# Softmax denominators of an attention block: running sums on two engines replaced by ones-products on TensorE

## The chip, the cores and the metric

One Trainium2 chip, all 8 cores, each running the same program on its own share of the queries. There is no exchange between the cores. The metric is device time in microseconds of the slowest core, from one launch. Engines are named PE (TensorE), DVE (VectorE), ACT (ScalarE), POOL (GpSimd) and SP (SyncE, which here only issues DMAs).

## The reference, cut to what matters

An adaLN block: modulation, layer norm, causal attention with 32 query heads over 8 key/value heads, an output projection, then layer norm and a routed linear layer. The part that the change touches is the softmax inside the attention:

```
Q = apply_rope((X @ Wq).reshape(Bs, Ts, H, dh))        # H = 32, dh = 32, Ts = 2048, Bs = 2
K = apply_rope((X @ Wk).reshape(Bs, Ts, Hkv, dh))      # Hkv = 8, G = H // Hkv = 4
V = (X @ Wv).reshape(Bs, Ts, Hkv, dh)
scores = einsum('bkgtd,bksd->bkgts', Qh, Kh) / sqrt(dh)
scores = where(causal, scores, -inf)
attn = softmax(scores, axis=-1)
out = einsum('bkgts,bksd->bkgtd', attn, Vh)
x = x + ga * (out.reshape(Bs, Ts, C) @ Wo)
```

The softmax needs, for every query, the sum of its exponentials over all keys: the denominator. The kernel divides by it after the product with V.

## The kernel before

Each core owns every fourth query of one batch (512 queries) and needs all 2048 keys. The program has three stages: projections with modulation (until about 290 us in the profiled execution), attention (300 to 710 us), then output projection and linear layer. Within attention the outer loop runs over the 8 key/value heads g; each has 4 query heads h, which share keys and values.

Attention of one g works on transposed scores: keys on partitions, queries on columns. Keys come in 16 tiles k of 128; queries in 16 units u of 32 positions by 4 heads, so 128 columns. Key tile k sees only units k to 15. A *step* is one key tile against up to 4 units: one score product of up to 512 columns (L1387, plus a mask product L1390 on the diagonal) into one of two PSUM banks, and one exponential on ACT (L881) which writes into `probs`, a ring of PB = 7 tiles. There are NS = 40 steps for each g, 320 in all, and one global order of steps n in which all engines are written out by hand. `LAST_STEP[k]` is the last step of tile k.

Around the steps:

- `max_round` (PE, L1361 with mask L1365) computes the scores of the *next* g in the other orientation, 40 rounds, into a ring of four PSUM banks; `maximum` (DVE, L1073) reduces each round to a row maximum. The maxima become the shift that the next g's scores carry as two extra rows; this runs SHIFT_LEAD = 8 steps ahead of the steps that use it and ends with a small DMA (`shift_row`).
- `products(g, k)` (PE, L1401), PV_LAG = 2 steps behind the exponentials of tile k: for each of 4 heads one matmul of the value tile (128x32) by the probabilities, fp32, units k to 15, so 512 - 32k columns, into 32 partitions of one PSUM bank. In the profile an fp32 matmul is two instructions, so such a group counts 8.
- `add_probs`: the running sum over key tiles, in `sums`. POOL adds units 0 to 12, DVE units 13 to 15 (ADD_LAG = 2 steps behind). An exponential that reuses a buffer of the ring waits for `products` and for both adders.
- `denominators(g)` (PE, L1411), DEN_LAG = 6 steps after the last step: 4 matmuls of ones (128x32) by `sums`, 512 columns, into another bank. `read_den` (ACT, L838) copies it out, `invert` (DVE, L1106) takes reciprocals in 4 pieces, `output` and `output_low` (POOL, L736, L740) scale and split the result.
- In the last g there are no rounds for a next one. Instead the first five blocks of Wo are split in high and low parts on DVE (L1116, L1124) and used in `attention_out` (PE, L1433), at steps written out in WO_STEP, and three more fill blocks follow the last step.

After attention SP waits for the last `products` to load the residual input over the value tiles and then the linear layer's weights.

Of the kernel before, what the change touches and what calls it, by code (L numbers as in the profile page):

```python
# [10 lines left out]
ALU = mybir.AluOpType  # L11
# [118 lines left out]

DVE_UNIT = 13
ADD_UNITS = {"pool": (0, DVE_UNIT), "dve": (DVE_UNIT, NT)}
NADD = {who: u1 - 1 for who, (_, u1) in ADD_UNITS.items()}

PB = 7
# [5 lines left out]
PV_LAG = 2  # L141
ADD_LAG = 2
OUTPUT_LAG = 8
LOW_AFTER = 6
OUTPUT_AFTER = 4
TAIL_TILE = 8
DEN_LAG = 6
ROUND_COST = 120
O_READ = LAST_STEP[-1] + PV_LAG + 1
DEN_READ = LAST_STEP[-1] + DEN_LAG + 1  # L150
INVERT = [DEN_READ + 1 + 2 * i for i in range(PIECES_INV)]
O_SPLIT = NS + LAST_STEP[OUTPUT_AFTER] + OUTPUT_LAG
END = (HKV - 1) * NS + DEN_READ

# [75 lines left out]
def program(nc, io, out):  # L230
# [11 lines left out]
    with ExitStack() as ctx:  # L242
# [40 lines left out]
        probs = [at(a, f"probs{i}", [P, NT, G, QU]) for i, a in enumerate((80, 88, 96, 104, 112, 120, 64))]  # L283
        sums = at(128, "sums", [P, NT, G, QU])
        ot = at(144, "ot", [P, 2, KB, TOWN], F32R)
# [111 lines left out]
        pv_done = sem("pv_done")  # L397
        added = {"pool": sem("pool_added"), "dve": sem("dve_added")}
        den_done = sem("den_done")
        den_read = sem("den_read")  # L400
# [61 lines left out]
        def split_g(i):  # L462
# [5 lines left out]
            return stage_g[i % F_STAGE][:, :], dst[:, 0, :], dst[:, 1, :]  # L468

        def add_probs(engine, eng, who, g, k):  # L470

            count = g * NADD[who] + k
            u0, u1 = ADD_UNITS[who]
            u = max(u0, k)
            eng.wait_ge(exp_done, g * NS + LAST_STEP[k] + 1)
            new = probs[(g * NT + k) % PB][:, u:u1, :, :]
            if k == 1:
                first = probs[(g * NT) % PB]
                if g:

                    eng.wait_ge(den_done, g)
                if u0 < k:
                    engine.tensor_copy(sums[:, 0:k, :, :], first[:, 0:k, :, :])  # L483
                before = first[:, u:u1, :, :]
            else:
                eng.wait_ge(added[who], count - 1)
                before = sums[:, u:u1, :, :]
            engine.tensor_tensor(sums[:, u:u1, :, :], before, new, ALU.add).then_inc(added[who], 1)  # L488

        def added_up(eng, g, k):  # L490

            for who in ADD_UNITS:
                eng.wait_ge(added[who], g * NADD[who] + min(max(k, 1), NADD[who]))

        with nc.Block() as block:
# [166 lines left out]
            def _(pool):  # L662
# [84 lines left out]
                for g in range(HKV):  # L747
                    for k in range(1, DVE_UNIT):
                        add_probs(nc.gpsimd, pool, "pool", g, k)
                        if g and k == OUTPUT_AFTER:  # L750
                            output(g - 1)
                        if g and k == LOW_AFTER:
                            output_low(g - 1)

# [11 lines left out]
            def _(act):  # L766
# [67 lines left out]
                def read_den(g):  # L834
                    act.wait_ge(den_done, g + 1)
                    if g:
                        act.wait_ge(rden_done, g)
                    nc.scalar.activation(den[:, :], den_ps, ACT.Copy).then_inc(den_read, 1)  # L838
# [5 lines left out]
                def weight_high_g(i):  # L844
                    src, hi, _ = split_g(i)
                    if i < NFP:
                        act.wait_ge(fstage_in[i % F_STAGE], 16 * (i // F_STAGE + 1))
                    else:
                        act.wait_ge(consts_in, 16 * (NCONST - 2))
                    if i < KB:  # L850

                        act.wait_ge(pv_done, HKV * NT - 4)
                        added_up(act, HKV - 1, NT - 5)
                    if i == KB:

                        act.wait_ge(pv_done, HKV * NT)
                        act.wait_ge(den_done, HKV)
# [12 lines left out]
                for n in range(ALL_STEPS):  # L870
                    g, s = divmod(n, NS)
                    if n < ALL_STEPS:
# [3 lines left out]
                        if u0 == k and tile >= PB:  # L876

                            act.wait_ge(pv_done, tile - PB + 1)
                            before, kb = divmod(tile - PB, NT)
                            added_up(act, before, kb)  # L880
                        nc.scalar.activation(probs[tile % PB][:, u0:u1, :, :].rearrange("p u h r -> p (u h r)"),  # L881
                                             s_exp[:, n % 2, 0:(u1 - u0) * P], ACT.Exp, scale=SCALE).then_inc(exp_done, 1)
                    if n >= O_READ and (n - O_READ) % NS == 0:
                        read_o((n - O_READ) // NS)
                    if n >= DEN_READ and (n - DEN_READ) % NS == 0:
                        read_den((n - DEN_READ) // NS)
                    if n >= O_SPLIT and (n - O_SPLIT) % NS == 0:
# [41 lines left out]
            def _(dve):  # L929
# [196 lines left out]
                def last_output(n):  # L1126

                    cols = slice(n * P, (n + 1) * P)
                    if n == 0:
                        dve.wait_ge(den_done, HKV)  # L1130
                        dve.wait_ge(pv_done, HKV * NT)
# [12 lines left out]
                for r in EARLY:  # L1144
                    use_ring(r)
                for n in range(ALL_STEPS + ADD_LAG):
# [130 lines left out]
            def _(pe):  # L1277
# [115 lines left out]
                def products(g, k):  # L1393
# [6 lines left out]
                    for h in range(G):  # L1400
                        ins = nc.tensor.matmul(o_ps[h * D:(h + 1) * D, k * QU:TOWN], v[:, k, g * D:(g + 1) * D],  # L1401
                                               probs[tile % PB][:, k:NT, h, :], start=k == 0, stop=k == NT - 1)
                    ins.then_inc(pv_done, 1)

                def denominators(g):

                    if g:
# [106 lines left out]
                for n in range(END):  # L1514
# [8 lines left out]
                    at_step = n - LAST_STEP[-1] - DEN_LAG  # L1523
                    if at_step >= 0 and at_step % NS == 0:
                        denominators(at_step // NS)
                    for product, wo_step in zip(WO_EARLY, WO_STEP):
# [120 lines left out]
```

## Time and profile before

| | |
|---|---|
| median of 3 runs | 839.07 us (835.34 to 844.9) |
| the profiled execution | 815.47 us |
| span of its slowest core (core 4) | 813.5 us; the 8 cores 789.6 to 813.5 us |
| PE busy on core 4 | 697.6 us (86%) |
| DVE, ACT, POOL busy | 529.4 (65%), 286.8 (35%), 320.2 us (39%) |

A span runs from a core's first to its last instruction; the profiled execution's time has 2 us more around it. PEclk is the clock that the chip granted TensorE, in shares of 2.4 GHz; only two levels appear, 1.00 (2.4 GHz) and 0.50 (1.2 GHz), and values between are mixtures over a stretch. All rows are of core 4 unless a line says otherwise.

### The profile page before, as it was taken

Reading aid. Unit: us, or ns where it says so; the run is one execution under the profiler, and the core shown is the slowest. Engines: PE = TensorE matmul, PEld = TensorE weight load, DVE = VectorE, ACT = ScalarE, POOL = GpSimd, SP = SyncE. Lnnn points to the kernel's source line nnn. Section 1 sums busy time; section 2 is a strip of 40 time slices with the busy share of each in tenths; the row PEclk is TensorE's granted clock in tenths of the full one; section 3 lists DMA queues with packets and bytes.
Section 4 is the critical chain, followed back from the end, with each engine's and each line's share of the span. In section 5 each row is a group of like instructions: output and inputs, shape, how many; then the busy total and the mean of one; then the engine's idle time right before and its main releaser. Section 6 shows DMA issues by size and latency. Waiting matters only on the chain.

```text
span 813.5 us, 10561 instructions; the slowest of 8 cores (789.6 to 813.5 us)
## 1 busy us (share of the span) xinstructions
PE 697.6 (86%) x3932; PEld 434.5 (53%) x3932; DVE 529.4 (65%) x873; ACT 286.8 (35%) x528; POOL 320.2 (39%) x197
## 2 busy tenths in 40 slices
PE   0889798698989629989989899998998969898997
PEld 0566577486867514434434354443443435586876
DVE  4229653453638618997699967859759468657533
ACT  1142350416150015553445425335334424235220
POOL 1027433212123007494393925708519338362000
PEclk9999799899999959995799758659567579898999
DMA  8878669485954620210404013031000311361001
GB/s 240 258 227 270 195 193 279 131 238 164 290 132 107 102 31 1 36 44 1 78 1 79 1 19 61 1 58 23 1 1 1 93 52 52 113 248 41 27 27 52
DMA packets 102180, 80.67 MB, mean 99 GB/s; under 512 B 58257, under 2 KB 89361, under 8 KB 101458
## 3 DMA queue, kind: packets, MB, share of 16 engines
q1 hardware_dynamic: 102130, 80.01, 35.5%
q8 instruction: 31, 0.51, 0.3%
q14 instruction: 19, 0.16, 0.1%
HBM read 69.37 MB, written 10.49 MB: 98 GB/s over the span
## 4 chain that ended last, share of the span: by engine, by line
PE 44%; DVE 25%; DMA 15%; issue 5%; POOL 4%; SPq 3%; ACT 3%; DVEq 0%; ACTq 0%; POOLq 0%
PE ps L1387 9%; DVE sums L488 9%; DVE maxp L1073 7%; PE ps L1401 7%; PE ps L1575 7%; PE ps L1361 7%; DMA stage<-in_wmod 6%; PE ps L1327 4%; PE ps L1433 2%; DMA stage_g<-in_wT 2%; DMA rope<-in_rope 2%; PE ps L1287 2%; DMA x<-in_x 2%; DMA stage<-in_wq 2%; PE ps L1306 2%
## 5 line engine op out<-in xcount | busy, mean ns | idle before, releaser
L881 ACT ACTIVATE probs<-ps 128x512 f32<-128x512 f32 (+1 forms) x320 | 165.2, 534 | 251.5 <-PE ps L1387 139.0
L1073 DVE TENSOR_REDUCE maxp<-ps 128x1 f32<-128x512 f32 (+2 forms) x320 | 179.9, 597 | 81.5 <-PE ps L1361 61.6
L488 POOL TENSOR_TENSOR sums<-sums,probs 128x1408 f32<-128x1408 f32 (+10 forms) x88 | 174.5, 1983 | 60.5 <-ACT probs L881 54.2
L1387 PE MATMUL ps<-qst,kst 98*128 98x512 f32 (+1 forms) x320 | 164.3, 522 | 24.6 <-DMA qst<-shift_row 20.2
L1361 PE MATMUL ps<-kst,qst 96*128 96x512 f32 (+2 forms) x320 | 154.9, 498 | 20.8 <-DVE maxp L1073 17.4
L1387 PEld LDWEIGHTS ps<-qst,kst 98*128 98x128 f32 x320 | 75.3, 237 | 113.8 <-ACT probs L881 66.9
L488 DVE TENSOR_TENSOR sums<-sums,probs 128x384 f32<-128x384 f32 (+1 forms) x112 | 107.9, 963 | 11.6 <-ACT probs L881 10.8
L1401 PE MATMUL ps<-probs,v 128*32 128x512 f32 (+15 forms) x1024 | 107.0, 500 | 0.0
L1361 PEld LDWEIGHTS ps<-kst,qst 96*128 96x128 f32 x320 | 77.4, 242 | 38.1 <-DVE maxp L1073 35.9
L483 POOL COPY sums<-probs 128x128 f32<-128x128 f32 x8 | 2.3, 290 | 155.5 <-ACT probs L881 155.5
L1433 PE MATMUL ps<-wo,ot 128*128 128x512 f32 x192 | 50.8, 425 | 9.8 <-DVE wo L1124 9.8
L1344 PE MATMUL ps<-wv,hT 128*128 128x256 f32 x384 | 53.4, 294 | 4.4 <-DVE xcos L999 3.8
L1287 PE MATMUL ps<-stage,silu 128*32 128x256 f32 x384 | 30.5, 443 | 30.9 <-DMA stage<-in_wmod 30.9
L688 POOL TENSOR_TENSOR hT<-hf,hT 128x512 fp32r<-128x512 f32 x20 | 25.6, 1279 | 76.4 <-ACT hT L784 76.4
L698 POOL TENSOR_TENSOR qhl<-q,qhl 128x512 fp32r<-128x512 f32 x16 | 21.2, 1324 | 82.2 <-ACT qhl L798 82.2
L1344 PEld LDWEIGHTS ps<-wv,hT 128*128 128x128 f32 x384 | 50.4, 199 | 5.6 <-DVE xcos L999 4.1
L1575 PE MATMUL ps<-w,hT_g 128*128 128x512 f32 x192 | 49.8, 417 | 1.4 <-DVE hT_g L1217 1.4
L1327 PE MATMUL ps<-hT,wq 128*128 128x512 f32 x192 | 49.3, 410 | 1.9 <-POOL hT L688 1.0
L1433 PEld LDWEIGHTS ps<-wo,ot 128*128 128x128 f32 x192 | 38.7, 205 | 20.0 <-DVE wo L1124 10.2
L798 ACT ACTIVATE qhl<-q 128x512 fp32r<-128x512 f32 x16 | 10.1, 630 | 104.3 <-DVE q L1006 104.3
L1327 PE MATMUL ps<-hT,wk 128*128 128x512 f32 x192 | 45.2, 393 | 0.6 <-POOL hT L688 0.6
L783 ACT ACTIVATE hf<-ps,mod 128x512 f32<-128x512 f32 x40 | 31.4, 785 | 35.0 <-DVE mod L956 29.1
(123 smaller groups left out, 841.9 us busy)
## 6 DMA issues: line engine op xcount, KB each, us to landing
stage<-in_wmod SPq DMA_DIRECT2D x24, 1024.0 KB, 11.9
x<-in_x SPq DMA_DIRECT2D x8, 1024.0 KB, 9.3
qst<-q_scratch SPq DMA_DIRECT2D x96, 64.0 KB, 2.7
kst<-k_scratch SPq DMA_DIRECT2D x21, 256.0 KB, 4.5
stage<-in_wq SPq DMA_DIRECT2D x4, 1024.0 KB, 13.2
q_scratch<-qhl SPq DMA_DIRECT2D x8, 512.0 KB, 4.6
k_scratch<-qhl SPq DMA_DIRECT2D x8, 512.0 KB, 3.6
stage_g<-in_wo SPq DMA_DIRECT2D x8, 512.0 KB, 4.1
```

Source lines behind the costliest of these rows:

```text
L488: engine.tensor_tensor(sums[:, u:u1, :, :], before, new, ALU.add).then_inc(added[who], 1)
L783: nc.scalar.activation(hf[:, k % 2, :], tp[:, k % 2, :], ACT.Identity, bias=a, scale=b)
L881: nc.scalar.activation(probs[tile % PB][:, u0:u1, :, :].rearrange("p u h r -> p (u h r)"), s_exp[:, n % 2, 0:(u1 - u0) * P], ACT.Exp, scal ...
L1073: nc.vector.tensor_reduce(maxp[:, g % 2, u, t0 // ROUND_TILES:t0 // ROUND_TILES + 1], s_max[:, r % RING_BUFS, 0:(t1 - t0) * P], AX.X, ALU. ...
L1287: ins = nc.tensor.matmul(mod_ps[c:c + D, :], silu[:, k, :], wm[:, k, :], start=k < 4, stop=k >= KB - 4)
L1327: ins = nc.tensor.matmul(acc[:, u % 4, :], wp, hT[n % 2][:, hs, k, :], start=(k, ws, hs) == (0, 0, 0), stop=(k, ws) == (KB - 1, 1))
L1344: ins = nc.tensor.matmul(acc[:, u % 4, 0:KV], hT[n % 2][:, hs, k, a * P:(a + 1) * P], wv[:, ws, k, :], start=(k, ws, hs) == (0, 0, 0), sto ...
L1361: ins = nc.tensor.matmul(s_max[:, r % RING_BUFS, 0:(t1 - t0) * P], qst[i][0:3 * D, u, :], kst[i][0:3 * D, t0 * P:t1 * P], start=True, stop ...
L1387: ins = nc.tensor.matmul(s_exp[:, n % 2, 0:(u1 - u0) * P], kst[i][0:3 * D + 2, k * P:(k + 1) * P], qst[i][0:3 * D + 2, u0:u1, :], start=Tr ...
L1401: ins = nc.tensor.matmul(o_ps[h * D:(h + 1) * D, k * QU:TOWN], v[:, k, g * D:(g + 1) * D], probs[tile % PB][:, k:NT, h, :], start=k == 0, ...
L1433: ins = nc.tensor.matmul(y1[n][:, c, :], ot[:, o_s, k, n * P:(n + 1) * P], wo[k][:, w_s, c * CH:(c + 1) * CH], start=k == first and (o_s, ...
L1575: ins = nc.tensor.matmul(bank, hT_g[:, n % 2, hs, k, :], wp, start=(j, hs, ws) == (0, 0, 0), stop=c0 is None and (j, hs) == (KB - 1, 1))
```

## The change

`sums`, `add_probs`, `added_up` and `denominators` are removed, with every wait on the two adders. `products(g, k)` now issues, after its four PV matmuls, four more: ones (128x32) by the same probabilities, the same columns, accumulated over k in the denominator's bank. `read_den` follows `read_o` at once (four steps earlier than before), and `invert` moves with it. POOL's `output` and `output_low` stand at the head of each g.

```
-        sums = at(128, "sums", [P, NT, G, QU])
-O_READ = LAST_STEP[-1] + PV_LAG + 1
-DEN_READ = LAST_STEP[-1] + DEN_LAG + 1
-INVERT = [DEN_READ + 1 + 2 * i for i in range(PIECES_INV)]
+INVERT = [O_READ + 1 + 2 * i for i in range(PIECES_INV)]
-END = (HKV - 1) * NS + DEN_READ
+END = ALL_STEPS + PV_LAG + 3
...
# POOL
                 for g in range(HKV):
-                    for k in range(1, DVE_UNIT):
-                        add_probs(nc.gpsimd, pool, "pool", g, k)
-                        if g and k == OUTPUT_AFTER:
-                            output(g - 1)
-                        if g and k == LOW_AFTER:
-                            output_low(g - 1)
+                    if g:
+                        output(g - 1)
+                        output_low(g - 1)
...
# ACT
                 def read_den(g):
-                    act.wait_ge(den_done, g + 1)
+                    act.wait_ge(pv_done, (g + 1) * NT)
...
                             act.wait_ge(pv_done, tile - PB + 1)
-                            before, kb = divmod(tile - PB, NT)
-                            added_up(act, before, kb)
...
                         read_o((n - O_READ) // NS)
-                    if n >= DEN_READ and (n - DEN_READ) % NS == 0:
-                        read_den((n - DEN_READ) // NS)
+                        read_den((n - O_READ) // NS)
...
# DVE
-                    for k in range(1, NT):
-                        at_step = n - LAST_STEP[k] - ADD_LAG
-                        if at_step >= 0 and at_step % NS == 0 and at_step // NS < HKV:
-                            add_probs(nc.vector, dve, "dve", at_step // NS, k)
...
# PE
                     for h in range(G):
-                        ins = nc.tensor.matmul(o_ps[h * D:(h + 1) * D, k * QU:TOWN], v[:, k, g * D:(g + 1) * D],
+                        nc.tensor.matmul(o_ps[h * D:(h + 1) * D, k * QU:TOWN], v[:, k, g * D:(g + 1) * D],
+                                         probs[tile % PB][:, k:NT, h, :], start=k == 0, stop=k == NT - 1)
+                    if k == 0 and g:
+                        pe.wait_ge(den_read, g)
+                    for h in range(G):
+                        ins = nc.tensor.matmul(den_ps[h * D:(h + 1) * D, k * QU:TOWN], ones[:, :],
                                                probs[tile % PB][:, k:NT, h, :], start=k == 0, stop=k == NT - 1)
                     ins.then_inc(pv_done, 1)
-
-                def denominators(g):
-
-                    if g:
-                        pe.wait_ge(den_read, g)
-                    added_up(pe, g, NT - 1)
-                    for h in range(G):
-                        ins = nc.tensor.matmul(den_ps[h * D:(h + 1) * D, :], ones[:, :], sums[:, :, h, :], start=True, stop=True)
-                    ins.then_inc(den_done, 1)
```

## Rows read from the trace of the kernel before

**Rows 1.** The page: the chain that ended last, by engine.
```profile
PE 44%; DVE 25%; DMA 15%; issue 5%; POOL 4%; SPq 3%; ACT 3%; DVEq 0%; ACTq 0%; POOLq 0%
```

**Rows 2.** Stretches between two `denominators`: start:end, length, busy of each engine, PEclk, DMA.
```profile
300.60:343.60 43.00, 41.91 (x263) 20.33 (x266) 38.28 (x64) 24.36 (x47) 25.35 (x13) 0.91 0.08 13
...
396.94:439.65 42.71, 37.34 (x253) 17.82 (x249) 40.77 (x62) 21.96 (x43) 27.98 (x15) 1.00 0.15 30
...
547.84:602.51 54.67, 52.05 (x253) 24.28 (x249) 41.48 (x62) 22.09 (x43) 27.69 (x15) 0.66 0.06 15
602.51:650.40 47.89, 45.08 (x229) 19.40 (x224) 33.93 (x46) 21.82 (x43) 28.37 (x15) 0.68 0.14 40
650.40:709.53 59.13, 46.71 (x258) 27.35 (x251) 43.83 (x33) 19.26 (x38) 31.29 (x15) 0.84 0.19 58
```

**Rows 3.** Stretches of 5 us around a fall and a rise of the clock.
```profile
565.00:570.00 5.00, 3.74 (x16) 1.60 (x16) 5.00 (x6) 1.46 (x4) 4.86 (x4) 0.74 0.01 3
...
575.00:580.00 5.00, 5.00 (x24) 1.79 (x23) 4.13 (x7) 2.13 (x4) 2.90 (x3) 0.50 0.00 0
...
605.00:610.00 5.00, 4.89 (x26) 2.28 (x25) 4.59 (x6) 3.43 (x7) 3.30 (x2) 1.00 0.00 0
```

**Rows 4.** PE's longest wait (total us, times, longest), 396.9 to 439.7.
```profile
PE ps L1361 <- DVE maxp L1073: 4.0, 5, 1.6
```

**Rows 5.** The same view, 547.8 to 602.5.
```profile
PE ps L1361 <- DVE maxp L1073: 2.4, 3, 1.4
```

**Rows 6.** The same view, the last head, 650.4 to 709.5.
```profile
PE ps L1433 <- DVE wo L1124: 9.8, 3, 6.5
```

**Rows 7.** Groups of instructions: busy us, mean ns | idle before.
```profile
L1073 DVE TENSOR_REDUCE maxp<-ps 128x1 f32<-128x512 f32 (+2 forms) x320 | 179.9, 597 | 81.5 <-PE ps L1361 61.6
L488 DVE TENSOR_TENSOR sums<-sums,probs 128x384 f32<-128x384 f32 (+1 forms) x112 | 107.9, 963 | 11.6 <-ACT probs L881 10.8
...
L1106 DVE RECIPROCAL rden<-den 128x128 f32<-128x128 f32 x28 | 26.3, 940 | 10.6 <-ACT den L838 10.6
...
L1124 DVE TENSOR_TENSOR wo<-stage_g,wo 128x1024 fp32r<-128x1024 f32 x8 | 13.0, 1638 | 0.4 <-ACT wo L861 0.2
...
L838 ACT ACTIVATE den<-ps 128x512 f32<-128x512 f32 x1 | 0.6, 592 | 0.0
```

**Rows 8.** PE in order of time (start, us): groups at full clock, then at half.
```profile
435.55 0.27 PE L1401 MATMUL ps<-probs,v 128*32 128x32 f32 x8
435.75 0.50 PE L1387 MATMUL ps<-qst,kst 98*128 98x512 f32 x1
...
438.77 1.06 PE L1401 MATMUL ps<-probs,v 128*32 128x512 f32 x8
439.65 1.04 PE L1411 MATMUL ps<-sums,ones 128*32 128x512 f32 x8
440.62 0.50 PE L1387 MATMUL ps<-qst,kst 98*128 98x512 f32 x1
...
600.80 1.94 PE L1401 MATMUL ps<-probs,v 128*32 128x512 f32 x8
602.51 1.93 PE L1411 MATMUL ps<-sums,ones 128*32 128x512 f32 x8
604.38 0.76 PE L1387 MATMUL ps<-qst,kst 98*128 98x512 f32 x1
```

**Rows 9.** Last head, PE in order of time: two of the blocks of Wo.
```profile
664.21 5.49 PE L1433 MATMUL ps<-wo,ot 128*128 128x512 f32 x12 [6.55 <-DVE wo L1124]
...
673.68 3.03 PE L1433 MATMUL ps<-wo,ot 128*128 128x512 f32 x12
```

**Rows 10.** Core 0: PE's first denominator group.
```profile
350.56 1.04 PE L1411 MATMUL ps<-sums,ones 128*32 128x512 f32 x8
```

**Rows 11.** Core 0: the stretch after its last denominator group, columns as in rows 2.
```profile
700.90:804.70 103.80, 95.99 (x463) 76.76 (x462) 57.04 (x119) 28.66 (x61) 17.77 (x10) 0.97 0.22 82
```

**Rows 12.** PE in order of time: a run of 24 projection products of 512 columns.
```profile
121.18 5.73 PE L1327 MATMUL ps<-hT,wk 128*128 128x512 f32 x24
```

More of the change, by code:

```diff
@@ L128 @@
 ROUNDS = [(u, t0, min(t0 + ROUND_TILES, u + 1)) for u in range(NT) for t0 in range(0, u + 1, ROUND_TILES)]
-DVE_UNIT = 13
-ADD_UNITS = {"pool": (0, DVE_UNIT), "dve": (DVE_UNIT, NT)}
-NADD = {who: u1 - 1 for who, (_, u1) in ADD_UNITS.items()}
 PB = 7
@@ L141 @@
 PV_LAG = 2
-ADD_LAG = 2
 OUTPUT_LAG = 8
-LOW_AFTER = 6
 OUTPUT_AFTER = 4
 TAIL_TILE = 8
-DEN_LAG = 6
 ROUND_COST = 120
 O_READ = LAST_STEP[-1] + PV_LAG + 1
-DEN_READ = LAST_STEP[-1] + DEN_LAG + 1
-INVERT = [DEN_READ + 1 + 2 * i for i in range(PIECES_INV)]
+INVERT = [O_READ + 1 + 2 * i for i in range(PIECES_INV)]
 O_SPLIT = NS + LAST_STEP[OUTPUT_AFTER] + OUTPUT_LAG
-END = (HKV - 1) * NS + DEN_READ
+END = ALL_STEPS + PV_LAG + 3
 def max_schedule():
@@ L397, in program @@
         pv_done = sem("pv_done")
-        added = {"pool": sem("pool_added"), "dve": sem("dve_added")}
-        den_done = sem("den_done")
         den_read = sem("den_read")
@@ L468, in split_g @@
             return stage_g[i % F_STAGE][:, :], dst[:, 0, :], dst[:, 1, :]
[L470 to L478, printed above, removed]
-                if g:
[L481 to L493, printed above, removed]
         with nc.Block() as block:
@@ L852, in weight_high_g @@
                         act.wait_ge(pv_done, HKV * NT - 4)
-                        added_up(act, HKV - 1, NT - 5)
                     if i == KB:
                         act.wait_ge(pv_done, HKV * NT)
-                        act.wait_ge(den_done, HKV)
                     if i < NFP and F_PIECES[i][0] == "w" and W_AT[F_PIECES[i][1]] in WO_AT:
@@ L1129, in last_output @@
                     if n == 0:
-                        dve.wait_ge(den_done, HKV)
                         dve.wait_ge(pv_done, HKV * NT)
@@ L1145, in _ @@
                     use_ring(r)
-                for n in range(ALL_STEPS + ADD_LAG):
+                for n in range(ALL_STEPS):
                     for r in RING_AT.get(n, ()):
                         use_ring(r)
-                    for k in range(1, NT):
-                        at_step = n - LAST_STEP[k] - ADD_LAG
-                        if at_step >= 0 and at_step % NS == 0 and at_step // NS < HKV:
-                            add_probs(nc.vector, dve, "dve", at_step // NS, k)
                     for i, at_step in enumerate(INVERT):
@@ L1400, in products @@
                     for h in range(G):
-                        ins = nc.tensor.matmul(o_ps[h * D:(h + 1) * D, k * QU:TOWN], v[:, k, g * D:(g + 1) * D],
+                        nc.tensor.matmul(o_ps[h * D:(h + 1) * D, k * QU:TOWN], v[:, k, g * D:(g + 1) * D],
[4 more added lines that the diff above has]
+                        ins = nc.tensor.matmul(den_ps[h * D:(h + 1) * D, k * QU:TOWN], ones[:, :],
                                                probs[tile % PB][:, k:NT, h, :], start=k == 0, stop=k == NT - 1)
                     ins.then_inc(pv_done, 1)
-                def denominators(g):
-                    if g:
-                        pe.wait_ge(den_read, g)
-                    added_up(pe, g, NT - 1)
-                    for h in range(G):
-                        ins = nc.tensor.matmul(den_ps[h * D:(h + 1) * D, :], ones[:, :], sums[:, :, h, :], start=True, stop=True)
-                    ins.then_inc(den_done, 1)
                 def attention_out(k, tiles):
@@ L1522, in _ @@
                             products(at_step // NS, k)
-                    at_step = n - LAST_STEP[-1] - DEN_LAG
-                    if at_step >= 0 and at_step % NS == 0:
-                        denominators(at_step // NS)
                     for product, wo_step in zip(WO_EARLY, WO_STEP):
```

## The prediction

> **What bounds the kernel now.** I read the chain of work that ended last first: PE holds 44% of the span and DVE 25% [rows 1], so neither bounds it alone. The page's averages don't say where they alternate, so I cut the attention stage at the denominator groups, one stretch for each key/value head [rows 2]. Two kinds of stretch of the same work show up. In one, core 4's 396.94 to 439.65, the clock is granted in full; it takes 42.7 us, DVE is busy 40.8 of them and PE only 37.3: DVE is the bound. The other kind, such as 547.84 to 602.51, takes 54.7 us at a mean clock of 0.66, with PE busy 52.1 and DVE 41.5: PE is the bound, at half speed for part of it. Of core 4's five middle heads four are of the second kind.
>
> The stretches of 5 us show how one turns into the other [rows 3]. Some 18 us into a head DVE and POOL are both full (5.00 and 4.86 of 5), PE has gaps (3.74 busy) and the clock falls to its half level. It then stays there for the rest of the head although PE reads busy 5.00 of 5, and returns at the next head's start, behind the widest groups. What opens the gaps is in the list of waits: in the full-clock head PE waits 4.0 us for the reduction of the maxima, in five pieces [rows 4]. The reductions are late because they stand in DVE's queue behind the adds. So the adds cost twice: the PE waits in a head, and the fall of the clock that follows them, some 12 us more (54.7 against 42.7).
>
> **What it removes.** DVE loses 112 adds, 107.9 us, 13.5 a head, and 8 first adds of about the same kind; it keeps 40 reductions (179.9/8 = 22.5 us) and 4 reciprocals (3.8) [rows 7]. That leaves about 27 us of DVE work in a head of over 42. POOL loses nearly all its 28 us in a head. I take PE's waits for DVE to be gone, and with them the gaps that precede the falls. What is late next is PE itself. PE's need for a head at full clock is then what it was busy there, 37.3 us [rows 2], rounded to 37.5 for what a record may miss.
>
> **What it adds.** Each of the 128 PV groups gets a second group of the same width, and 8 groups of 512 columns go. The price at full clock, by starts [rows 8]: the PV group of 512 columns takes 439.65 - 438.77 = 0.88 us until the denominator group begins, and that one 0.97 until the next score product. The narrowest, 32 columns, takes 0.20. Through 0.20 and 0.97 the slope is 0.77/480 = 1.60 ns a column, so a group costs 0.15 us + 1.6 ns a column. A head has 16 groups with 4352 columns: 2.4 + 7.0 = 9.4 us, less the 0.97 that it had: +8.4. The bound below: in a pair the change of kind costs only once, and the step from PV to denominators shows 0.88 where 0.97 stands at a pair's end, so 0.09 us a group may not be paid twice: 9.4 - 16 x 0.09 - 0.97 = +7.0. Above: the half-clock price. There the two groups take 1.71 and 1.87 us; at 1.87/512 = 3.65 ns a column a head pays 15.9 less 1.87 = +14. I take +8.2, nearer to the rows at full clock, since nothing that is left opens gaps.
>
> **Moves.** `read_den` now follows `read_o` on ACT without an exponential between. Two copies of 0.59 us [rows 7] in a row delay the next exponential by one more copy; with two score banks PE feels at most that, +0.5 us a head. Behind it PE's k = 0 denominator group waits for `den_read`, three steps later: nothing. The reciprocals move four steps earlier in DVE's queue, to where it has slack now; POOL's two ops wait for them and ACT's `o_high` for POOL, both many steps ahead of need. Exponentials wait for `products` alone on the ring of 7; the pair ends under 1 us later, and the ring is four tiles ahead. These cost nothing while PE is the bound; without that cover the reciprocals would hold reductions up by 3.8 us a head, which DVE did before too.
>
> **The sum**, core 4, in its own profiled execution (span 813.5, time 815.5). Old stretch from 300.6 to 709.53, 408.9 us.
>
> - Head 0: 43.0 less 0.8 of short waits (an estimate, a fifth of those in rows 4), plus 8.2, plus about 3.3 because its two first pairs fall in the half-clock start (0.91 mean clock): 53.7.
> - Heads 1 to 5: 37.5 + 8.2 + 0.5 = 46.2 each, 231.
> - Head 6 has 24 PE instructions fewer (229 against 253 [rows 2]), at some 0.11 us each (the 37.3 us over 253 is 0.15, and most of these are masks or narrow): 37.5 - 2.7 + 8.2 + 0.5 = 43.5, before 47.9.
> - Last head: 59.1, less 9.8 of waits for the split of Wo [rows 6] (DVE's low parts mean 1.64 us here [rows 7], beside adds that go), less 2 x 2.46 because two of the Wo blocks ran at half clock (5.49 against 3.03 us) [rows 9], less 1.3 for its half-clock start, plus 8.2: 51.3.
>
> Together 379.5 us, 29 less. The tail doesn't shorten: SP's loads after attention wait for the last PV group, and the three fill blocks that stood ahead of the denominators now run beside DVE's last reciprocals. DVE may gain up to 4 us there, but the weight loads end later than it, so I count nothing.
>
> The metric is the slowest core. Without falls all cores take the same 379.5, and the latest starter becomes the slowest: core 0 reached its first denominator group at 350.56 [rows 10], 7 us behind core 4, and its tail is as long, 103.8 us [rows 11]. Its span comes to 784 + 7 = 791, the time to 793: 22.5 us under the profiled 815.5, 2.8%.
>
> **Against the median.** The three timed runs lie 20 to 29 us above the profiled one. If a late core falls in all its middle heads, the rows give 350.6 + 5 x 54.5 + 47.9 + 59.1 + 103.8 = 834 us, 836 with what lies around it, so more falls would explain most of the median. By that reading the new time is 793 and the gain 5.5%; if the surplus is something else and stays, it is 839 - 22.5 = 816.5. I take the middle, 805 us.
>
> **Rivals.**
>
> 1. *The clock still falls, and PE's added work is paid at half speed* (slower). Place: the middle of each head. A fallen head had 54.7 us with 2.4 us of waits [rows 5]; to that come five pairs at full clock (2240 columns, 4.3 us) and eleven at half (2112 columns x 1.71/512 us + 11 x 0.16, the difference of 1.87 and 1.71, = 8.8) less the old 1.87: 63.5 against 46.2, +17.3 each. From two fallen heads on the slowest core the gain of 22.5 is gone; five make 793 + 86 = 879. For it: PE stays at half clock while reading fully busy, so busy time alone is no protection. Against: the fall sits where DVE is 5.00 of 5 [rows 3], and so does every other fall of core 4 in a head. Chance 0.13. The Trainium skill, "TensorE: Matmul & The Clock Gate", in the section on HAM oscillation, ties a fall to long idle gaps between bursts; the longest wait in the full-clock head is 1.6 us [rows 4] and in a fallen one 1.4 [rows 5], so by that rule the waits for DVE would not be the cause and the falls would stay. The trace speaks against it by the place of the falls.
> 2. *PE's need is larger than its busy time says* (no change). Waiting hides weight loads: a head in which PE never waits could need 50 instead of 46 us (its loads are busy 17.8 us a head [rows 2], a fifth of that exposed). Eight heads: +30, 823, within 1% of the profiled time and 839 against the median. Chance 0.12.
> 3. *A lower level for dense work on all cores* (slower). A run of 24 products of 512 columns takes 5.73 us, 0.24 each [rows 12], so PE does dense work at full level here. A head's streaming is two times 17408 score columns at 0.24/512 (16.3 us) and two times 7.0 for the pairs, 30 us; if that took a quarter longer, eight heads would cost 60 us more, 853. Chance 0.05. The Trainium skill, same page, Part 1, names such a state, 13/16 of the clock once three cores of a die run dense matmuls; the row of 0.24 us shows the trace not in it.
>
> **How the numbers follow.** Forecast 0.70, rivals 0.13, 0.12 and 0.05. A change within 1% (8 us) is about what a measurement of this kernel cannot tell from none. Faster 0.74 (the forecast, and a single fall in one head beside the surplus), same 0.10, slower 0.16. The forecast's own cases span 793 - 8 (the lower bound of the groups, 8 x 1.2 = 10 less) to 823; a fall or two on the slowest core adds 17 each. Range 783 to 838.
>
> **What the new profile would show.** Step by step: no DVE or POOL adds, DVE near 27 us a head; PE's waits for the maxima near zero; PEclk 1.00 from the middle of head 0 to the end of attention; heads of 46 us, equal on all cores; second groups at 0.97 us for 512 columns; the first Wo block about 6 us earlier against its head's start. The prediction is wrong if heads stay over 50 us: at a clock of 0.66 that is rival 1, at 1.00 with PE full it is rival 2.

## The result, and the profile after

The two kernels ran on one chip in turn, ten timed executions each: 783.11 us is the median after (767.32 to 825.72), 834.51 us before (824.33 to 848.29). The ratio is 0.9346, with a 95% interval of 0.9246 to 0.9446: 6.5% faster, where the forecast of 805 stood for 4.1%. The ratio leaves out executions in which one die was disturbed, among them the two longest (822.86 and 825.72, one die's cores at a clock near 0.80), and those it keeps after the change took 771.91 to 777.26 us, less than the range of 783 to 838 allowed. The change was forecast the right way and too small: the median of 783.11 us stands at the very edge of that range, and put on the 839.07 us of the forecast the ratio gives 784.

The page of the profiled execution (792.40 us, span 790.6) has PE where the chain of the kernel before had PE and DVE by turns [rows 1]: busy time by engine, the chain by engine, the groups that answer to [rows 7].

```profile
PE 697.1 (88%) x4892; PEld 452.2 (57%) x4892; DVE 405.2 (51%) x753; ACT 285.1 (36%) x528; POOL 115.1 (15%) x93
...
PE 68%; DMA 16%; ACT 4%; POOL 4%; DVE 3%; SPq 3%; issue 2%; DVEq 0%; ACTq 0%; POOLq 0%
...
L1029 DVE TENSOR_REDUCE maxp<-ps 128x1 f32<-128x512 f32 (+2 forms) x320 | 181.5, 603 | 128.5 <-PE ps L1312 71.8
...
L1352 PE MATMUL ps<-probs,v 128*32 128x512 f32 (+15 forms) x1024 | 88.5, 419 | 0.0
L1357 PE MATMUL ps<-probs,ones 128*32 128x512 f32 (+15 forms) x1024 | 85.0, 405 | 0.0
```

DVE's share of the chain fell from 25 to 3%. PE's waits over the whole attention stage of that core, core 6 (target, releaser, total us, times, longest), name no reduction of maxima any more, where one head before had five of 1.6 us at most [rows 4]:

```profile
PE ps L1338 <- DMA qst<-shift_row: 15.4, 1, 15.4
PE ps L1338 <- ACT probs L838: 8.1, 19, 0.9
```

To compare heads I cut both kernels at the same place, the first score product of a head. Core 4 of the kernel before, columns as in [rows 2]: a head after a fall, a lighter one, head 6, the last head. Its eight heads take 38.2, 50.3, 45.8, 50.3, 54.7, 54.7, 49.9 and 61.0 us, 404.7 together, and the tail 109.3.

```profile
337.72:388.01 50.29, 46.82 (x253) 22.13 (x250) 42.35 (x65) 21.96 (x43) 27.70 (x15) 0.75 0.17 33
388.01:433.77 45.76, 40.74 (x253) 19.59 (x249) 39.94 (x61) 22.07 (x43) 27.98 (x15) 0.90 0.19 35
...
593.42:643.28 49.86, 47.30 (x237) 21.14 (x233) 38.60 (x56) 21.82 (x43) 28.37 (x15) 0.67 0.04 11
643.28:704.24 60.96, 48.28 (x246) 26.12 (x242) 40.46 (x30) 20.91 (x42) 31.17 (x15) 0.78 0.20 66
```

Core 4 of the changed kernel, from a second profile of it (769.63 us, span 767.3; cores 754.0 to 767.8): heads 0 to 2, head 6, the last head, the tail.

```profile
306.54:350.83 44.29, 44.18 (x337) 21.64 (x337) 23.64 (x43) 20.39 (x40) 0.00 (x0) 0.90 0.01 1
350.83:394.83 44.00, 43.08 (x373) 20.70 (x369) 26.90 (x48) 21.68 (x43) 2.56 (x2) 0.96 0.20 37
394.83:437.16 42.33, 41.40 (x374) 20.53 (x370) 26.90 (x48) 21.67 (x43) 2.56 (x2) 1.00 0.21 39
...
565.76:605.49 39.73, 38.80 (x357) 18.77 (x353) 22.11 (x38) 21.40 (x43) 2.56 (x2) 1.00 0.02 6
605.49:657.78 52.29, 49.09 (x358) 25.26 (x354) 15.37 (x16) 21.11 (x42) 3.42 (x2) 0.90 0.28 83
657.78:767.28 109.50, 100.28 (x526) 81.15 (x522) 57.33 (x121) 30.87 (x64) 16.75 (x10) 0.96 0.26 90
```

Look at the clock column. Five middle heads take 214.9 us where they took 255.7, and the falls to half in mid-head are gone on all eight cores; what is left are short falls near a head's start (0.96). Yet a head without a fall is hardly shorter than before: 42.3 against the 42.7 of [rows 2]. The change exchanged DVE's waits for PE's own work, almost one for one, and what it gained in the middle heads is the clock. Over the eight heads: middle heads -40.8 us, head 6 -10.1, the last -8.7 (-11 to -13 on other cores), head 0 +6.1; the tail is unchanged.

The first profile's core 6 took 49.8 us for its head 0, after it had started attention at 329 us. Its clock column shows a third level there, 0.81, in the head (second row), and in the projections, where 0.75 is a mixture of it with the half level (first row):

```profile
200.00:300.00 100.00, 87.88 (x502) 69.80 (x502) 47.97 (x102) 23.88 (x40) 21.63 (x16) 0.75 0.56 134
360.00:370.00 10.00, 10.00 (x77) 5.09 (x76) 5.24 (x10) 4.78 (x10) 0.00 (x0) 0.81 0.01 2
```

The profile of the kernel before has it too: two levels alone hold for core 4, whose rows were read, but not for every core. Its core 0, in the projections (cores 1, 6 and 7 read 0.81 in the same stretch, cores 2 to 5 read 0.98 to 1.00):

```profile
170.00:250.00 80.00, 77.39 (x521) 64.43 (x520) 38.62 (x86) 26.55 (x44) 17.37 (x14) 0.81 0.65 196
```

The start of a product group to the next start, changed kernel, core 6, PE in order of time: a pair of 480 columns and one of 32.

```profile
474.08 1.01 PE L1352 MATMUL ps<-probs,v 128*32 128x480 f32 x8
474.91 0.99 PE L1357 MATMUL ps<-probs,ones 128*32 128x480 f32 x8
475.82 0.50 PE L1338 MATMUL ps<-qst,kst 98*128 98x512 f32 x1
...
508.37 0.27 PE L1352 MATMUL ps<-probs,v 128*32 128x32 f32 x8
508.45 0.25 PE L1357 MATMUL ps<-probs,ones 128*32 128x32 f32 x8
508.63 0.50 PE L1338 MATMUL ps<-qst,kst 98*128 98x512 f32 x1
```

The first group of a pair costs 0.83 us at 480 columns and 0.08 at 32, the second 0.91 and 0.18. So the change of operand form (between these groups and the score products) is paid once a pair, and one more group costs the smaller number: over the 16 widths of a head 7.7 us, 6.8 beyond the one group of 512 columns that went. This is an estimate from two widths; a run below measures 6.4.

### The profile page after: what moved, and what is told of

It is laid out like the page before. It is cut to its first block, busy times and chain, and to the rows that moved or that the text cites. A ratio compares the mean times of both kernels' runs of the same rounds, so it can differ in the third digit from the quotient of the medians.

```text
span 790.6 us, 11912 instructions; the slowest of 8 cores (764.9 to 790.6 us)
## 1 busy us (share of the span) xinstructions
PE 697.1 (88%) x4892; PEld 452.2 (57%) x4892; DVE 405.2 (51%) x753; ACT 285.1 (36%) x528; POOL 115.1 (15%) x93
## 4 chain that ended last, share of the span: by engine, by line
PE 68%; DMA 16%; ACT 4%; POOL 4%; DVE 3%; SPq 3%; issue 2%; DVEq 0%; ACTq 0%; POOLq 0%
PE ps L1338 13%; PE ps L1352 10%; PE ps L1278 9%; DMA stage<-in_wmod 9%; PE ps L1312 8%; PE ps L1357 8%; PE ps L1519 7%; PE ps L1295 3%; DMA stage_g<-in_wT 2%; PE ps L1238 2%; DMA rope<-in_rope 2%; PE ps L1257 2%; PE ps L1380 2%; ACT probs L838 1%; POOL qhl L662 1%
## 5 line engine op out<-in xcount | busy, mean ns | idle before, releaser
L1338 PE MATMUL ps<-qst,kst 98*128 98x512 f32 (+1 forms) x320 | 139.4, 444 | 24.2 <-DMA qst<-shift_row 15.4
L1312 PE MATMUL ps<-kst,qst 96*128 96x512 f32 (+2 forms) x320 | 130.6, 426 | 2.9 <-DMA kst<-k_scratch 2.5
L1338 PEld LDWEIGHTS ps<-qst,kst 98*128 98x128 f32 x320 | 62.2, 196 | 96.8 <-issue 64.8
L1352 PE MATMUL ps<-probs,v 128*32 128x512 f32 (+15 forms) x1024 | 88.5, 419 | 0.0
L1357 PE MATMUL ps<-probs,ones 128*32 128x512 f32 (+15 forms) x1024 | 85.0, 405 | 0.0
L1312 PEld LDWEIGHTS ps<-kst,qst 96*128 96x128 f32 x320 | 65.8, 208 | 9.0 <-DVE maxp L1029 7.0
L1278 PE MATMUL ps<-hT,wq 128*128 128x512 f32 x192 | 52.3, 431 | 2.0 <-POOL hT L652 1.0
L759 ACT ACTIVATE qhl<-q 128x512 fp32r<-128x512 f32 x16 | 10.1, 629 | 118.7 <-DVE q L962 115.6
L1357 PEld LDWEIGHTS ps<-probs,ones 128*32 128x32 f32 x1024 | 32.1, 113 | 31.9 <-issue 24.9
L1278 PEld LDWEIGHTS ps<-hT,wk 128*128 128x128 f32 x192 | 44.4, 234 | 9.3
L1278 PEld LDWEIGHTS ps<-hT,wq 128*128 128x128 f32 x192 | 39.7, 212 | 11.0 <-POOL hT L652 1.4
L1257 PE MATMUL ps<-ident,x 128*128 128x128 f32 x160 | 32.8, 350 | 12.2 <-DVE x L933 9.8
```

The costliest lines, as they stand in the source:

```text
L1257: ins = nc.tensor.transpose(tp[:, k % 2, a * P:(a + 1) * P], x[:, a, k * P:(k + 1) * P], ident[:, :])
L1278: ins = nc.tensor.matmul(acc[:, u % 4, :], wp, hT[n % 2][:, hs, k, :], start=(k, ws, hs) == (0, 0, 0), stop=(k, ws) == (KB - 1, 1))
L1312: ins = nc.tensor.matmul(s_max[:, r % RING_BUFS, 0:(t1 - t0) * P], qst[i][0:3 * D, u, :], kst[i][0:3 * D, t0 * P:t1 * P], start=True, stop ...
L1338: ins = nc.tensor.matmul(s_exp[:, n % 2, 0:(u1 - u0) * P], kst[i][0:3 * D + 2, k * P:(k + 1) * P], qst[i][0:3 * D + 2, u0:u1, :], start=Tr ...
L1357: ins = nc.tensor.matmul(den_ps[h * D:(h + 1) * D, k * QU:TOWN], ones[:, :], probs[tile % PB][:, k:NT, h, :], start=k == 0, stop=k == NT - 1)
```

## The experiments

The question that the comparison leaves: DVE and POOL were relieved and PE was filled in one edit. Which of the two keeps the clock up? And what of the gain is which part's? Lengths of middle heads (heads 1 to 5) below go from first score product to first score product, on all cores unless one is named.

**The changed kernel again**, as the base for the others (no edit).

> The changed kernel as it is, for a profile to set beside the others of this chip. Both theories: heads of 42.4 us where the clock is granted in full (that is what the changed kernel's first profile shows), against 42.7 us (full clock) and 53 to 55 us (with a fall) before; ratio 0.92 to 0.95.

Measured 772.92 us, before 828.80 on that chip, ratio 0.9369 (0.9193 to 0.9545). Middle heads 42.3 or 43.9.

**Both engines' adds kept, beside the PE groups**: the changed kernel with the sums still built and never read by PE, so that their buffer is freed by the adds themselves.

```
+ADD_UNITS = {"pool": (0, DVE_UNIT), "dve": (DVE_UNIT, NT)}
...
+                        add_probs(nc.gpsimd, pool, "pool", g, k)
...
+                            add_probs(nc.vector, dve, "dve", at_step // NS, k)
...
-                    eng.wait_ge(den_done, g)
+                    eng.wait_ge(added[who], count - 1)
```

> TensorE does the denominators as in the changed kernel, and VectorE and GpSimd add the running sums as before, which nothing reads (the ring of probability tiles still waits for them). Theory A (the adds hold VectorE's reductions back, TensorE waits, and the clock falls behind the waits): waits for the reductions come back, 2 to 5 us a head, VectorE busy about 41 us of each head, and either heads of 44 to 47 us at full clock or, with falls, of 55 to 63 us; total 1 to 8% slower than the changed kernel. Theory B (the denser work on TensorE is what holds the clock up, whatever VectorE does): no falls, TensorE's clock 1.00 throughout attention, heads of 42 to 43 us, same as the changed kernel.

Measured 785.80 us, 0.9521 (0.9446 to 0.9596). The middle head, core 4:

```profile
434.83:477.16 42.33, 41.40 (x373) 20.52 (x369) 39.82 (x63) 21.67 (x43) 27.39 (x15) 1.00 0.21 39
...
604.67:658.61 53.94, 50.25 (x355) 25.88 (x355) 41.34 (x30) 21.11 (x42) 31.10 (x15) 0.87 0.26 77
```

Its PE waits from 350 to 560 us, and the same row of the changed kernel:

```profile
PE ps L1383 <- ACT probs L879: 4.1, 10, 0.6
```
```profile
PE ps L1338 <- ACT probs L838: 4.1, 10, 0.6
```

DVE is as busy as in the kernel before (39.8 against 40.8 us [rows 2]) and the head is as long as the changed kernel's, 42.33 us at full clock. So theory B of the expectation held and A failed: in the middle heads DVE's relief is worth nothing once PE has the groups. It is worth 4 to 6 us in the last head (53.9 to 55.5 against 48.1 to 49.8 on most cores) and 1.5 in head 6 (41.2 against 39.7), where DVE has the split of Wo beside them. The two medians differ by 12.9 us; the heads account for 6 to 8 of that, and the slowest core of this profile also began attention 7 us later (319.1 us against 312.2), for which no run shows a cause.

**One engine's adds kept.** `ADD_UNITS = {"pool": (0, DVE_UNIT)}`, and in the other kernel `{"dve": (DVE_UNIT, NT)}`.

> As the kernel with both adds, but only GpSimd's remain (units 0 to 12), again as a load that nothing reads. Theory A: VectorE's reductions read PSUM and lasted 0.60 us with and without GpSimd's adds beside them, so heads stay at 42 to 43 us without falls; in the last head VectorE's splits of Wo are stretched again (3.8 us against 0.6), which costs up to 6 us there; total 0 to 1% slower than the changed kernel. Rival C (GpSimd's long adds themselves hold the exponentials' ring or VectorE back): waits of TensorE come back, 2% or more slower.

> As the kernel with both adds, but only VectorE's remain, nobody reads them. Both adds together cost 5 to 6 us in the last head (54 to 55 us against 48 to 50) and nothing elsewhere; GpSimd's alone cost nothing there (48 to 50). If it takes both (VectorE's add standing behind GpSimd's in the use of memory: 2.5 us against 0.5), VectorE's alone cost nothing: last head 48 to 50 us, adds at 0.5 us each, time as the changed kernel's. If VectorE's adds alone delay the splits of Wo: last head 52 us or more.

Measured 775.27 us, 0.9392 (0.9317 to 0.9467), and 776.44 us, 0.9407 (0.9290 to 0.9524): each the same as the changed kernel within the intervals, last heads 48.1 to 49.8 (one core 52.3, as core 4 of the changed kernel has). So only both together cost. The groups of DVE's adds fit that; beside POOL's adds, then alone (busy us, mean ns):

```profile
L486 DVE TENSOR_TENSOR sums<-sums,probs 128x384 f32<-128x384 f32 (+1 forms) x112 | 111.4, 995 | 7.0 <-ACT probs L879 5.7
```
```profile
L486 DVE TENSOR_TENSOR sums<-sums,probs 128x384 f32<-128x384 f32 (+1 forms) x112 | 58.8, 525 | 22.4 <-ACT probs L876 21.7
```

**Relief alone**: nobody adds, and PE gets no groups beyond one of 512 columns a head. The kernel leaves the denominators out: that one group multiplies a constant tile, so its time is a measure of PE's need and not of a usable kernel.

```
-                                                probs[tile % PB][:, k:NT, h, :], start=k == 0, stop=k == NT - 1)
+                    if k == 0:
...
+                            ins = nc.tensor.matmul(den_ps[h * D:(h + 1) * D, :], ones[:, :], filler[:, :], start=True, stop=True)
```

> Leaves the denominators out: in each head one group of 512 columns of ones by a constant tile stands in their place, all other ones-products are gone, and nobody adds. It measures what TensorE needs in a head without them. Theory A with the price read from the changed kernel (6.4 us a head for the 15 further groups): heads of 36 us, no falls, about 50 us faster than the changed kernel in 8 heads. The price that was forecast, 8.2 us a head: heads of 34 us. Theory B (only the denser work holds the clock up): falls come back, heads of 45 us or more with a mean clock under 0.8.

Measured 722.67 us, 0.8759 (0.8675 to 0.8844). Core 2 and core 0:

```profile
375.10:411.01 35.91, 34.97 (x254) 17.11 (x250) 26.67 (x48) 21.69 (x43) 2.55 (x2) 1.00 0.24 45
```
```profile
417.19:454.68 37.49, 36.56 (x253) 17.43 (x250) 26.76 (x48) 21.69 (x43) 2.56 (x2) 0.95 0.23 43
```

Relief alone keeps the clock too, so here A held and B, that only the denser work holds the clock up, failed: with DVE at 26.7 us a head nothing falls in mid-head, and what is left are short falls near a head's start that cost 1.6 us each (35.9 against 37.5), of which more below. The first of the two heads is PE's need without DVE's waits, and it includes one group of 512 columns: 42.3 less 35.9 is the price of all the rest, 6.4 us.

**Filling alone**: the kernel before, adds and all, with products that nobody uses (the denominators overwrite them), early in a head, and in a second kernel late (`if 6 <= k <= 15:`).

```
+                    if 1 <= k <= 5:
+                        if g:
+                            pe.wait_ge(den_read, g)
+                        for h in range(G):
+                            ins = nc.tensor.matmul(den_ps[h * D:(h + 1) * D, k * QU:TOWN], ones[:, :],
+                                                   probs[tile % PB][:, k:NT, h, :], start=True, stop=True)
```

> The kernel before, adds and all, plus ones-products of key tiles 1 to 5 whose result is thrown away (2080 columns, 3.5 us of TensorE a head at full clock), in the stretch of the head where VectorE is full. The kernel with both adds had shown that heads without falls need no relief of VectorE. Theory A2 (TensorE runs ahead of VectorE early in a head, its gaps there bring the clock down, and any work that fills them keeps it up): falls in mid-head rare, heads of 42 to 43.5 us in place of 43 to 55, and the kernel 3 to 5% FASTER than before although it only does more. Rival D (a TensorE with more work is just slower, and the gain of the change is the relief of VectorE and GpSimd): 3.5 us a head at full clock or more at half, 2 to 5% slower than before.

> The same with key tiles 6 to 15 (1760 columns, 3.2 us a head at full clock, 6.5 at half), in the part of a head where TensorE already reads fully busy. Theory A2: the gaps are earlier, so the clock falls as before and the added work is paid at half clock: fallen heads of 57 to 61 us, the kernel 3 to 6% slower than before. If any denser work would do, wherever it stands (theory B as first put): no falls, faster than before by 3% or more.

Measured: early 775.53 us (767.66 to 803.15) and late 804.49 (795.62 to 819.88), with the kernel before at 838.95 (825.65 to 851.82) on that chip (four to seven executions each, no interval). Filling early, core 2, a head and the last one:

```profile
387.18:427.54 40.36, 39.09 (x293) 18.51 (x289) 38.41 (x63) 21.74 (x43) 27.72 (x15) 1.00 0.21 40
...
588.90:648.66 59.76, 48.90 (x282) 26.15 (x283) 40.90 (x33) 20.93 (x42) 30.93 (x15) 0.86 0.25 75
```

Its waits over four heads, and those of the kernel before over as many:

```profile
PE ps L1361 <- DVE maxp L1073: 3.2, 4, 0.8
```
```profile
PE ps L1361 <- DVE maxp L1073: 11.9, 14, 1.6
```

Products that nobody reads make a kernel some 7% faster: middle heads of 40.4 us, of which only a few fell (42.6 to 45.1 on cores 4, 5 and 7). Its last head stays as long as before, 59.8 to 61.7, since DVE is not relieved there. Filling late is the control. Two stretches of 5 us on its core 4, the second with the clock at half though PE reads nearly fully busy:

```profile
410.00:415.00 5.00, 3.62 (x22) 1.85 (x22) 5.00 (x6) 2.64 (x5) 4.86 (x3) 1.00 0.00 0
415.00:420.00 5.00, 4.97 (x18) 2.23 (x17) 5.00 (x7) 1.58 (x3) 4.45 (x3) 0.50 0.00 0
...
430.00:435.00 5.00, 5.00 (x59) 2.84 (x51) 4.97 (x11) 1.79 (x4) 2.92 (x3) 1.00 0.02 5
```

PE has gaps while DVE is full, as in [rows 3], and the clock falls behind them; but it is back within the head, where before it came back at the next head's start. Middle heads took 43.9 to 47.7 us; 32 of the 40 on the eight cores fell, each some 23 us after its start, and all were back at 1.00 in the same head. The 3 to 6% slower that were expected did not come, the kernel is some 4% faster than before. So there are two things: the gaps come ahead of the fall, and products placed behind it bring the clock back sooner.

**DVE relieved, all adds on POOL**: the kernel before with `ADD_UNITS = {"pool": (0, NT)}`.

> The kernel before with every add on GpSimd (units 0 to 15) and none on VectorE; TensorE's work as before. It relieves VectorE without giving TensorE anything to do. Theory A2: VectorE at 27 us a head is no longer behind, so no waits for the reductions; GpSimd's columns grow from 27.7 to some 39 us a head, which becomes the bound: heads of 39 to 42 us, the clock falling only if TensorE waits for the ring of probability tiles in long pieces; 3 to 7% faster than before. Rival E (what counts is only that TensorE is dense): TensorE needs 35 us of 40, has gaps, and falls stay: heads of 48 us or more, same as before or slower.

Measured 788.87 us against 838.95 (no interval), with middle heads of 40.6 to 50.0 us where 39 to 42 were expected. Two heads of core 4, and its PE waits from 338 to 490 us:

```profile
437.13:486.45 49.32, 47.43 (x253) 22.41 (x249) 26.99 (x48) 21.76 (x43) 38.55 (x19) 0.71 0.18 33
486.45:527.03 40.58, 38.68 (x253) 18.85 (x249) 26.52 (x48) 21.40 (x42) 30.62 (x15) 0.90 0.21 40
```
```profile
PE ps L1383 <- ACT probs L881: 7.4, 5, 1.8
PE ps L1407 <- POOL sums L488: 0.9, 1, 0.9
```

DVE is free (27 us) and the clock still falls: the gaps now come by way of ACT, which in the same stretch itself waits 7.1 us for POOL's scaled outputs and 4.1 for POOL's sums:

```profile
ACT ot L842 <- POOL o L736: 7.1, 3, 2.4
ACT probs L881 <- POOL sums L488: 4.1, 2, 2.1
```

So the clock does not follow DVE's load: waits that come from POOL by way of ACT bring it down as well.

**The copy of the denominators one step later.** The changed kernel's heads are of two lengths, 42.3 and 43.9 at a clock of 0.96; the waits are those for ACT, 0.8 us a head.

```
+DEN_READ = O_READ + 1
-INVERT = [O_READ + 1 + 2 * i for i in range(PIECES_INV)]
+INVERT = [DEN_READ + 1 + 2 * i for i in range(PIECES_INV)]
```

> The changed kernel, with the copy of the denominators one exponential later than the copy of the output (and the reciprocals with it), so the two copies of 0.59 us no longer stand in a row on ScalarE. If the short falls of the clock at a head's start (heads of 43.9 in place of 42.3 us, mean clock 0.96) hang on TensorE's two waits of 0.6 and 0.2 us there: waits down to 0.2 to 0.4 us a head, heads of 41.9 on all cores, none with 0.96; 3 to 8 us in all. If they don't: heads as they are, 42.3 and 43.9.

Measured 764.74 us, 0.9312 (0.9253 to 0.9371), before 833.41. Core 4, and PE's waits of core 2 over five heads:

```profile
395.41:437.23 41.82, 41.36 (x373) 20.51 (x369) 26.69 (x48) 21.55 (x43) 2.55 (x2) 1.00 0.21 39
```
```profile
PE ps L1340 <- ACT probs L839: 1.1, 5, 0.2
```

All middle heads of all cores are 41.8 or 41.9 at 1.00, all last heads 47.6 or 47.7. So the falls at a head's start came with the two copies in a row and their waits of up to 0.6 us, at times; with the copies apart none is left. The total moves less than the interval is wide; the heads show it, the time does not prove it.

**Units 0 to 12 back on POOL**, the rest on PE, on top of the copy that follows its own step:

```
+DVE_UNIT = 13
...
+            nc.gpsimd.tensor_tensor(sums[:, k:DVE_UNIT, :, :], before, new, ALU.add).then_inc(added, 1)
...
+                    u = k if g == HKV - 1 else max(k, DVE_UNIT)
-                        ins = nc.tensor.matmul(den_ps[h * D:(h + 1) * D, k * QU:TOWN], ones[:, :],
-                                                probs[tile % PB][:, k:NT, h, :], start=k == 0, stop=k == NT - 1)
+                        ins = nc.tensor.matmul(den_ps[h * D:(h + 1) * D, u * QU:TOWN], ones[:, :],
+                                                probs[tile % PB][:, u:NT, h, :], start=k == 0, stop=k == NT - 1)
...
+                        ins = nc.tensor.matmul(den_ps[h * D:(h + 1) * D, 0:DVE_UNIT * QU], ones[:, :],
+                                               sums[:, 0:DVE_UNIT, h, :], start=True, stop=True)
```

> The changed kernel with part of the work given back to GpSimd: in heads 0 to 6 it sums units 0 to 12 as before, TensorE multiplies that sum by ones once (416 columns), and takes units 13 to 15 of each key tile directly (96 columns or fewer); VectorE adds nothing; the last head is as in the changed kernel. Ones-products of a head fall from 7.7 us to about 0.8 for the sum and 16 x 0.15 to 0.2 = 2.4 to 3.2 for the narrow ones. With TensorE the bound (what the changed kernel shows): heads of 38 to 39.5 us, 7 x 3.5 = 25 us less, 3% faster than the changed kernel. If GpSimd's sums (27.4 us a head) or the wait for them come into the path: heads of 40 us or more.

> The split kernel once more, for an interval. Heads of 37.1 us on all cores as in its first profile; ratio to the kernel before 0.88 (725 to 741 us against 826 to 852).

> The split kernel with GpSimd summing units 0 to 13 in place of 0 to 12; TensorE's ones-products narrow from 96 to 64 columns. TensorE the bound: 13 groups less by 32 columns, 0.05 us each, less 0.05 for the wider sum: heads of 36.5 to 36.7 in place of 37.1 us, 4 us in all, too little to be told by time. GpSimd's share grows from 27.4 to some 31 us a head; if it becomes the bound: waits for the ring or for the sum, heads of 37.5 or more.

Measured 741.30 us at first (838.95 before, no interval), then 729.66, 0.8856 (0.8820 to 0.8892); with `DVE_UNIT = 14` 735.07, 0.8921 (0.8855 to 0.8988). A middle head and the last, 13 units and then 14:

```profile
383.20:420.37 37.17, 37.07 (x381) 20.68 (x377) 26.66 (x48) 21.71 (x43) 26.20 (x15) 1.00 0.23 44
...
566.47:614.19 47.72, 45.46 (x366) 24.39 (x362) 15.23 (x16) 21.05 (x42) 3.71 (x4) 1.00 0.31 94
```
```profile
390.45:426.94 36.49, 36.39 (x385) 20.69 (x378) 26.68 (x48) 21.70 (x43) 29.97 (x17) 1.00 0.24 45
...
570.56:623.53 52.97, 47.72 (x369) 24.88 (x362) 15.23 (x16) 21.17 (x43) 7.85 (x7) 0.94 0.27 84
```

This is the fastest kernel here that computes its denominators: 729.66 us against the 764.74 of the one with its copy apart, on the same chip, 4.6% less. PE is 37.07 of 37.17 us busy, and POOL does beside it what PE paid 4.65 us a head for (41.82 - 37.17). One unit more saves 0.7 us in a middle head and loses some 5 in the last (52.3 to 53.9 against 47.7), where PE now waits for POOL's sums (570 to 623 us) and the clock reads 0.94 to 0.97. The two nearly cancel over eight heads, and the intervals of the two totals overlap:

```profile
PE ps L1368 <- ACT probs L867: 2.9, 6, 0.7
PE ps L1395 <- POOL sums L479: 2.3, 1, 2.3
```

## Why the prediction was right in direction and short in size

- *DVE's queue makes PE wait, the waits make the clock fall*: right for the kernel before. Filling early, which shortens the waits, and relief alone, which takes away what makes them, both do away with the long falls (all but 5 of 40 middle heads with the filling); with filling late and with all adds on POOL waits and falls are both there. The new profile was foreseen too in the tail, DVE's 27 us a head, the vanished waits, and the clock at 1.00 from head 1 (0.96 in some heads).
- *"nothing that is left opens gaps"*: nearly so. The two copies in a row were costed at +0.5 us, and with them apart a head is 0.5 us shorter (41.8 against 42.3). What had no term is the small fall behind them, 1.6 us more in some heads.
- *"PE's need ... is then what it was busy there, 37.3 us"*, rounded to 37.5: this step failed. Relief alone has the head at 35.9 us, with 0.8 of waits: 35.1. A PE that waits reads busy for longer than it needs. The full-clock head before is 6.8 us longer than relief alone's for the same number of products (42.7 against 35.9), but the lists name only 4.2 us more of waits (5.0 against 0.8); the rest reads as busy (37.3 us against 35.0). Part of it shows behind a mask product, which reads busy for 0.23 us whether the next product starts 1.61 us or 0.04 us after its start. Kernel before, core 4, PE in order of time:

```profile
412.44 0.23 PE L1390 MATMUL ps<-mask,ident_b 128*128 128x128 bf16 x1
414.05 0.38 PE L1361 MATMUL ps<-kst,qst 96*128 96x256 f32 x1 [1.37 <-DVE maxp L1073]
...
422.68 0.23 PE L1390 MATMUL ps<-mask,ident_b 128*128 128x128 bf16 x1
422.72 0.48 PE L1361 MATMUL ps<-kst,qst 96*128 96x512 f32 x1
```

- *The pair price*, +8.2 with a lower bound of +7.0: this term was mis-sized too. It measured 6.4, below the bound. I had the right row, 0.88 against 0.97 for the change of form, but applied 0.09 to each group; at 32 columns the first of a pair costs 0.08 where I had 0.20.
- Together a middle head is 35.1 + 6.4 + 0.8 (all waits, for the copies and others) = 42.3, not 37.5 + 8.2 + 0.5 = 46.2: five of them 211.6 us instead of 231, or 214.9 on core 4 of the second profile with its two small falls. Of the other heads the changes compare: head 6 -10.1 us where I had -4.4, the last -8.7 to -13 for -7.8, head 0 +6.1 for +10.7. The first Wo block came 5 us earlier against its head's start on that core and 7.5 to 9 on the others, where 6 were forecast. On that core the eight heads gave 53.5 us for the 29 of the sum; the tail gave nothing, as forecast, and the slowest core was the latest starter of the eight in the first profile (core 6, 329 us) and in the second (core 1, 312).
- *Against the median* I took the middle of two readings, 805 between 793 and 816.5. The falls are the likelier cause of the surplus over the profiled execution, as the first reading had it: after the change the second profile (769.63 us) and its median (772.92) lie 3 us apart, where 20 to 29 us lay between them before. No run separates this further. That part of the miss was a choice and not a measurement.
- *Rival 1*, the clock still falls: no head did in mid-head. The Trainium skill, "TensorE: Matmul & The Clock Gate", in its section on HAM oscillation, ties a fall to long idle gaps; the falls in the middle heads of the kernel before went with waits of at most 1.6 us. The same page's section on psum-queue depth-cycling says that frequent micro-idles between groups are enough. With that one the traces agree: the kernel before has 14 waits in four heads, none over 1.6 us, and falls; with the early filling it has 4 for DVE, none over 0.8, and in those heads no fall.
- *Rival 2*, 50 us for a head without waits: wrong by the same runs, 42.3.
- *Rival 3*, a lower level for dense work: it exists, and the reading against it was too narrow. The row of 0.24 us is core 4's [rows 12]; cores 0, 1, 6 and 7 of that same profile stand at 0.81 in their projections. In the changed kernel's first profile core 6 shows it in its projections and in head 0, which at a mean clock of 0.80 takes 49.0 us between denominator groups instead of 42.4. It reaches into head 1 at the latest, so it bears on head 0 (46.0 to 49.9 us in that profile, 43.4 to 44.7 in the second) and hardly on the middle heads. The Trainium skill, same page, Part 1, has 13/16, which is 0.8125; the trace agrees with the level. The prediction cites it for three cores of a die at dense work; in the profile before all four cores of each die did the same projections and only two of each read 0.81, so here the measurement decides. What makes a core or a die enter it wasn't tried.

What I did not see beforehand: PE's added work is itself a cure. I reasoned that relief of DVE is what saves the clock and that the pairs only cost; with both adds kept the same middle heads result. Once PE has the groups, taking the adds away matters in the last two heads alone.

## What to carry to other kernels

- Where the clock column of a stretch shows falls to half with PE reading full, look for short waits ahead of the fall, not for PE's load; a change is to be judged first by whether it closes them, from whichever side.
- The busy time of a PE that waits overstates its need. Take the need from a stretch without waits, or sum starts, and price a group by its step to the next start in its own neighbourhood.
- Once PE is the bound and full, hand what it took over back to an idle engine, so far as that engine is done before PE asks: 13 units on POOL gave 4.6% more, and a fourteenth gave nothing beyond it, as what it saved in each head it lost in the last.

## What was not expected of the hardware

- A product that nobody reads can pay: five groups of them in a head brought 838.95 to 775.53 us, ten narrower ones later in the head 804.49.
- DVE's add of two fp32 tiles in SBUF takes 525 ns by itself and 995 ns beside POOL's adds, in the same place of the same kernel. The Trainium skill, "GPSIMD Engine Reference", section 8, has VectorE's instructions with two SBUF inputs contend with GpSimd; the traces agree, and give it 1.9 times here.
- A third level of the clock, 0.81, beside 1.00 and 0.50. In the profiles it comes to pairs of cores (0 and 1, 6 and 7 in the projections of the kernel before).
